# Setup and dense part in one phase, closing part as one stream of 16 staged groups

**Profile.** The page is one execution under the profiler, slowest core; times in us unless marked ns, Lnnn a source line. Parts: engine busy times, 40 slices in busy tenths (PEclk is TensorE's granted clock), DMA queues, the critical chain, the costliest instruction groups (busy, mean ns, idle before and its releaser), DMA issues. The chain is left out here.

```text
span 3661.5 us, 85875 instructions
## 1 busy us (share of the span) xinstructions
PE 3358.0 (92%) x24380; PEld 1840.6 (50%) x24380; DVE 1813.9 (50%) x3600; ACT 2309.2 (63%) x3252; POOL 1241.6 (34%) x1212
## 2 busy tenths in 40 slices
PE   4996999999999999999999999999999999999776
PEld 3663444444444444444444444444444444444565
DVE  4872444444444444444444444444444444444444
ACT  1443666667766767676767676766676766676222
POOL 1110333333333333333333333333333333333100
PEclk8997999999999999999999999999999999999888
DMA  3555999999999999999999999999999999999443
GB/s 111 179 185 198 365 370 375 375 375 374 372 374 376 378 373 378 374 372 373 373 372 378 375 372 374 377 377 375 374 372 372 375 375 374 375 373 383 132 103 92
DMA packets 468102, 1221.73 MB, mean 334 GB/s; under 512 B 92256, under 2 KB 176736, under 8 KB 468064
## 3 DMA queue, kind: packets, MB, share of 16 engines
q1 hardware_dynamic: 468064, 1221.26, 92.1%
HBM read 624.38 MB, written 596.65 MB: 333 GB/s over the span
## 5 line engine op out<-in xcount | busy, mean ns | idle before, releaser
L805 DVE CUSTOM_DVE_ANT_0 at_pos_in<-at_ps_con,at_pos_in 128x1024 f32<-128x1024 f32 x1024 | 1254.0, 1225 | 1580.2 <-PE at_ps_con L693 1435.2
L842 POOL TENSOR_SCALAR at_pos_in<-at_pos_in,at_neg_max 128x1024 f32<-128x1024 f32 x1024 | 1145.5, 1119 | 1903.4 <-DVE at_neg_max L805 1903.4
L773 ACT ACTIVATE at_pos_out<-at_ps_pos 128x1024 f32<-128x1024 f32 x1024 | 1048.8, 1024 | 599.1 <-PE at_ps_pos L693 599.1
L782 ACT ACTIVATE at_prob<-at_ps_turn 128x512 f32<-128x512 f32 x2048 | 1110.7, 596 | 362.7 <-PE at_ps_turn L716 362.7
L693 PE MATMUL at_ps_con<-at_right,at_left 32*128 32x512 f32 x4096 | 1156.1, 640 | 149.7 <-DVE at_neg_max L805 148.5
L716 PEld LDWEIGHTS at_ps_turn<-keep_ident,at_pos_in 128*128 128x128 f32 x8192 | 898.8, 143 | 625.8 <-issue 426.8
L693 PE MATMUL at_ps_pos<-at_right,at_left 32*128 32x512 f32 x4096 | 1163.6, 644 | 25.9 <-DMA at_right<-scratch_pos_rows 18.0
L716 PE MATMUL at_ps_turn<-keep_ident,at_pos_in 128*128 128x128 f32 x8192 | 1113.7, 279 | 0.6
L728 PE MATMUL at_ps_pv<-at_prob,at_v_aug 128*32 128x512 f32 x4096 | 545.3, 605 | 0.8 <-issue 0.8
L693 PEld LDWEIGHTS at_ps_con<-at_right,at_left 32*128 32x128 f32 x4096 | 308.0, 183 | 340.8 <-ACT at_pos_out L773 200.7
L739 PEld LDWEIGHTS at_ps_head<-keep_fold,at_head_T 128*128 128x128 f32 x2048 | 247.8, 191 | 195.7 <-DVE at_head_T L813 148.6
(11 more groups left out here) (85 smaller groups left out, 1328.8 us busy)
## 6 DMA issues: line engine op xcount, KB each, us to landing
scratch_scores<-at_pos_out SPq DMA_DIRECT2D x1024, 512.0 KB, 7.6
at_pos_in<-scratch_scores SPq DMA_DIRECT2D x1024, 512.0 KB, 7.7
at_left<-scratch_qk_rows SPq DMA_DIRECT2D x512, 64.0 KB, 5.3
scratch_qk_rows<-de_qk SPq DMA_DIRECT2D x48, 512.0 KB, 5.7
de_x<-in_L_attn_x_dram SPq DMA_DIRECT2D x16, 512.0 KB, 4.7
scratch_x<-de_x_bo SPq DMA_DIRECT2D x16, 512.0 KB, 3.2
scratch_values<-de_values SPq DMA_DIRECT2D x8, 1024.0 KB, 5.1
at_right<-scratch_pos_rows SPq DMA_DIRECT2D x256, 32.0 KB, 5.8
```

What stands on the lines that cost most here:

```text
L773: act.activation(pos_out[:, t.slot, :], ps_pos[:, :, :].rearrange("p a m -> p (a m)"), ACT.Copy)\
L782: act.activation(prob[t.t // QUAD % 2][:, 4 * n:4 * n + 4, k * P:(k + 1) * P], ps_turn[:, n, :].rearrange("p (j i) -> p j i", i=P), ACT.Exp)\
L805: dve.tensor_tensor_reduce(pos_in[:, t.slot, :], ps_con[:, :, :].rearrange("p a m -> p (a m)"), pos_in[:, t.slot, :], -SCALE, 3.0e38, ALU. ...
L842: pool.tensor_scalar(pos_in[:, t.slot, :], pos_in[:, t.slot, :], -1.0, neg_max[:, t.slot:t.slot + 1], ALU.mult, ALU.add).then_inc(shifted, 1)
```

**Old kernel.**

| what | value |
|---|---|
| time, median of 3 | 3663.93 us (3661.96 to 3669.22) |
| the profiled execution, its own time | 3663.37 us |
| its span in the profile | 3661.5 us |
| PE (TensorE matmul) busy | 3358.0 us, 92% |
| DVE (VectorE) busy | 1813.9 us, 50% |
| ACT (ScalarE) busy | 2309.2 us, 63% |
| POOL (GpSimd) busy | 1241.6 us, 34% |
| DMA queue, share of 16 engines | 92.1% |
| mean granted TensorE clock | 0.978 of full speed |

**Reference program.**

```python
def ffn(x):                                   # three products in a row, then tanh
    return tanh(x @ weight @ aux_weight1 @ aux_weight2 + bias)

def attn(x):                                  # B=8, S=1024, H=16, dh=16
    xn = layernorm(x) * ln_g + ln_b
    q, k, v = xn @ Wq + bq, xn @ Wk + bk, xn @ Wv + bv
    p = pe @ Wp
    score = (q + u_bias) @ k.T + relative_shift((q + v_bias) @ p.T)
    return softmax(score * dh**-0.5) @ v @ Wo + bo

x = x + 0.5 * ffn(layernorm(x))
x = x + attn(layernorm(x))
x = x + 0.5 * ffn(layernorm(x))
```

**Modification.** Setup and dense phase become one block. The loads are spread over two queues: SyncE loads `x`, the matrices of the stack and the position table, ScalarE the rest. They have semaphores of their own. The layer norm of the first groups is done while weights load, and the products that fold the weights stand between the steps of the dense pipeline; the position product comes at step -1, and ScalarE, no longer VectorE, copies it out of PSUM. The closing phase becomes one unrolled stream of 16 groups in stages, with rings of 3 to 5 buffers, one load of heads for each batch in place of two, and four PSUM tensors of two banks. Its VectorE program does the statistics of one group and the normalising of another, so that the inverse root is made in between. The attention phase is not changed.

```diff
 X_RING = 5
+BIAS_LOADS = 14
 
...
-def setup_phase(nc, keep, a):
+def front_phase(nc, keep, a):
...
         @block.sync
@@ -321,9 +164,23 @@
             def load(g):
                 sp.dma_start(x[g % X_RING][:, :, :], rows[:, g, :, :]).then_inc(x_in[g % X_RING], 16)
 
-            for g in range(X_RING):
-                load(g)
+            load(0)
+            for dst, src in ((w_ffn, "L0_ffn_weight"), (aux1, "L0_ffn_aux_weight1"), (aux2, "L0_ffn_aux_weight2")):
+                sp.dma_start(dst[:, :, :], chunks(a[src])).then_inc(ffn_in, 16)
+            load(1)
+            sp.dma_start(w_pos[:, :, :], chunks(a["L0_attn_Wp"])).then_inc(pos_w_in, 16)
+            sp.dma_start(pe_T[:, :, :], chunks(a["pe_T"])).then_inc(pos_w_in, 16)
+            load(2)
+            load(3)
+            load(4)
+            sp.wait_ge(zeroed, 1)
+            with nc.allow_non_contiguous_dma(reason="the zero column"):
+                sp.dma_start(a["scores"].rearrange("n (t p c) -> p (n t) c", p=P, c=PITCH)[:, :, 0], zeros[:, :])\
+                    .then_inc(score_zero, 16)
             for g in steps:
+                if g == 0:
+                    sp.wait_ge(pos_copied, 1)
+                    sp.dma_start(a["pos_rows"].rearrange("(c p) m -> p c m", p=P), pos[:, :, :]).then_inc(pos_out, 16)
                 if real(g - 1) and g % 2 == 0:
                     b = (g - 1) // 2
                     sp.wait_ge(v_copied, g)
...
@@ -342,6 +199,8 @@
                     if real(g + 2 + X_RING):
                         sp.wait_ge(x1_ready, g + 3)
                         load(g + 2 + X_RING)
+            sp.wait_ge(score_zero, 16)
+            sp.wait_ge(pos_out, 16)
             for k in range(2):
                 sp.wait_ge(x1_out[k], 16 * GROUPS // 2)
                 sp.wait_ge(qk_out[k], 16 * 3 * GROUPS // 2)
...
@@ -349,7 +208,62 @@
 
         @block.tensor
         def _(pe):
+            def turn_weights():
+                pe.wait_ge(ffn_in, 16 * 4)
+                for k, w in enumerate((w_ffn, aux1)):
+                    for c in range(C):
+                        for r in range(C):
+                            ins = pe.transpose(ps_qk[:, k, c * D + r * P:c * D + (r + 1) * P],
+                                               w[:, r, c * P:(c + 1) * P], keep["ident"][:, :])
+                ins.then_inc(w_turned, 1)
+
+            def second_third():
+                pe.wait_ge(w_copied, 1)
+                for r in range(C):
+                    for k in range(C):
+                        ins = pe.matmul(ps_qk[:, 2, r * D:(r + 1) * D], turned_w[:, 1, k, r * P:(r + 1) * P],
+                                        aux2[:, k, :], start=(k == 0), stop=(k == C - 1))
+                ins.then_inc(aux_mm, 1)
+
+            def biases():
+                pe.wait_ge(bias_in, 16 * BIAS_LOADS)
+                pe.wait_ge(ln_b_spread, 1)
+                for k in range(C):
+                    pe.matmul(ps_b[:, 0, 0:D], ln_b_rep[:, k, :], keep["wv"][:, k, :], start=(k == 0),
+                              stop=(k == C - 1))
+                for i, w in enumerate(("wq", "wk")):
+                    for c in range(C):
+                        for k in range(C):
+                            ins = pe.matmul(ps_b[:, 1, 2 * i + c:2 * i + c + 1], keep[w][:, k, c * P:(c + 1) * P],
+                                            cols[:, LN_B, k:k + 1], start=(k == 0), stop=(k == C - 1))
+                ins.then_inc(bias_mm, 1)
+
+            def whole_ffn():
+                pe.wait_ge(aux_copied, 1)
+                for r in range(C):
+                    for k in range(C):
+                        ins = pe.matmul(ps_qk[:, 3, r * D:(r + 1) * D], turned_w[:, 0, k, r * P:(r + 1) * P],
+                                        aux12[:, k, :], start=(k == 0), stop=(k == C - 1))
+                ins.then_inc(w3_mm, 1)
+
+            def positions():
+                pe.wait_ge(pos_w_in, 32)
+                pe.wait_ge(w3_copied, 1)
+                for c in range(C):
+                    for n in range(2):
+                        for k in range(C):
+                            ins = pe.matmul(ps_qk[:, 2 * c + n, :], w_pos[:, k, c * P:(c + 1) * P],
+                                            pe_T[:, k, n * 512:(n + 1) * 512], start=(k == 0), stop=(k == C - 1))
+                ins.then_inc(pos_mm, 1)
+
+            turn_weights()
+            biases()
+            second_third()
             for g in steps:
+                if g == -2:
+                    whole_ffn()
+                    pe.wait_ge(w3_copied, 1)
+                    pe.wait_ge(bq_k_ready, 1)
                 if real(g + 3):
                     pe.wait_ge(z1_ready, g + 4)
                     if real(g - 2):
...
@@ -371,6 +285,8 @@
                     elif real(g - 2):
                         pe.wait_ge(v_copied, g - 1)
                     rows_times(pe, ps_a, z2T[(g - 1) % 2], keep["wv"]).then_inc(v_mm, 1)
+                if g == -1:
+                    positions()
                 if real(g + 1):
                     pe.wait_ge(z2_ready, g + 2)
                     if real(g + 2):
...
@@ -381,7 +297,10 @@
                         .then_inc(turned2, 1)
                 if real(g):
                     pe.wait_ge(zT2, g + 1)
-                    if real(g - 1):
+                    if g == 0:
+                        pe.wait_ge(pos_copied, 1)
+                        pe.wait_ge(qkv_scaled, 1)
+                    else:
                         pe.wait_ge(q_copied, g)
                         pe.wait_ge(k_copied, g)
                     for i, w in enumerate(("wq", "wk")):
...
@@ -393,7 +312,27 @@
 
         @block.scalar
         def _(act):
+            act.dma_start(keep["ident"][:, :], a["ident"]).then_inc(ffn_in, 16)
+            with nc.allow_non_contiguous_dma(reason="vectors of 256 by feature"):
+                for k, v in ((LN_B, a["L0_attn_ln_b"]), (LN_G, a["L0_attn_ln_g"]), (BQ, a["L0_attn_bq"]),
+                             (BK, a["L0_attn_bk"]), (U, a["L0_attn_u_bias"].rearrange("h d -> (h d)")),
+                             (V, a["L0_attn_v_bias"].rearrange("h d -> (h d)"))):
+                    act.dma_start(cols[:, k, :], by_feature(v)).then_inc(bias_in, 16)
+            for name, src in (("wv", "L0_attn_Wv"), ("wq", "L0_attn_Wq"), ("wk", "L0_attn_Wk"), ("wo", "L0_attn_Wo")):
+                act.dma_start(keep[name][:, :, :], chunks(a[src])).then_inc(bias_in, 16)
+            for dst, src in ((keep["b_ffn"], "L0_ffn_bias"), (keep["bo"], "L0_attn_bo"), (bv_row, "L0_attn_bv")):
+                act.dma_start(dst[:, :], a[src].partition_broadcast(P)).then_inc(bias_in, 16)
+            act.dma_start(keep["fold"][:, :], a["fold"]).then_inc(bias_in, 16)
+            act.wait_ge(w_turned, 1)
+            act.activation(turned_w[:, :, :, :].rearrange("p k c n -> p k (c n)"), ps_qk[:, 0:2, :], ACT.Copy)\
+                .then_inc(w_copied, 1)
+            act.wait_ge(aux_mm, 1)
+            act.activation(aux12[:, :, :].rearrange("p c n -> p (c n)"), ps_qk[:, 2, :], ACT.Copy).then_inc(aux_copied, 1)
             for g in steps:
+                if g == -2:
+                    act.wait_ge(w3_mm, 1)
+                    act.activation(keep["w3"][:, :, :].rearrange("p c n -> p (c n)"), ps_qk[:, 3, :], ACT.Copy)\
+                        .then_inc(w3_copied, 1)
                 if real(g + 3):
                     act.wait_ge(turned1, g + 4)
                     if real(g + 1):
...
@@ -414,6 +353,10 @@
                 if real(g + 2):
                     act.wait_ge(biased, g + 3)
                     act.activation(act_in[g % 2][:, :, :], act_in[g % 2][:, :, :], ACT.Tanh).then_inc(tanhed, 1)
+                if g == -1:
+                    act.wait_ge(pos_mm, 1)
+                    act.activation(pos[:, :, :].rearrange("p c m -> p (c m)"),
+                                   ps_qk[:, :, :].rearrange("p b m -> p (b m)"), ACT.Copy).then_inc(pos_copied, 1)
                 if real(g + 1):
                     act.wait_ge(turned2, g + 2)
                     if real(g - 1):
...
@@ -491,7 +434,34 @@
+            def spread_ln_b():
+                dve.wait_ge(bias_in, 16 * BIAS_LOADS)
+                for c in range(C):
+                    ins = dve.tensor_copy(ln_b_rep[:, c, :], cols[:, LN_B, c:c + 1].to_broadcast([P, P]))
+                ins.then_inc(ln_b_spread, 1)
+
+            def biases():
+                dve.wait_ge(bias_mm, 1)
+                dve.tensor_tensor(keep["bv"][:, :], ps_b[:, 0, 0:D], bv_row[:, :], ALU.add)
+                dve.tensor_tensor(bq_k[:, :, :].rearrange("p i c -> p (i c)"), ps_b[:, 1, 0:4],
+                                  cols[:, BQ:BK + 1, :].rearrange("p i c -> p (i c)"), ALU.add).then_inc(bq_k_ready, 1)
+                dve.wait_ge(bq_k_ready, 1)
+                dve.tensor_tensor(keep["b_qk"][:, 0, :], bq_k[:, 0, :], cols[:, U, :], ALU.add)
```

(201 more changed lines are left out.)

198 lines of the change are left out of this document (14 added, 184 removed).

**Estimate beforehand.** The prediction left the attention (about 3080 us) untouched and took TensorE to bound the new closing stream. Front 24 us plus closing 67 us gave 91 us: 3663.9 - 91 = 3573 us, 3561 to 3590 in 8 of 10 cases.

**Effect.** Change in run time: -2.6%.

The changed kernel takes 3570.78 us (median of 4, 3566.95 to 3574.54) against 3666.36 us (median of 4, 3661.96 to 3669.22) of the kernel before: 95.6 us less, ratio 0.974 with an interval of 0.9723 to 0.9757. Its profiled execution has a span of 3568.8 us and a mean granted TensorE clock of 0.989.

What follows compares the result with a forecast made beforehand.

Steps and rivals of the forecast that it cites:

- The loop was the bound before: Closing phase before: 28 us per batch of two groups, set by the chain through TensorE and VectorE, neither alone.
- TensorE is the bound of the stream: New closing phase: TensorE sets 9.3 us a group in place of 14; phase 173 us, gain 67 us.
- The mis-sized term: Closing stream's full step: 16 turns 1.91 us plus 32 matmuls 7.17 us; 14 full steps take 130 us.
- The interlock of VectorE and TensorE: Closing stream, a likelier miss: VectorE's wait for products and TensorE's for the residual interlock, 10 us or more a group.
- its three terms: Front: first w3 product 27 us earlier, position product takes back about 3, TensorE full from there; gain 24 us.
- TensorE full from there on: Front: from the position product at step -1 on, TensorE is full in either version.
- late loads: Front, a likelier miss: loads land late behind 5 MB of prefetch, not at 16 us.
- The position product: Front: 7.8 us in the setup, moved to step -1 where TensorE idled 5.33 us; takes back about 3 us.
- a term 9.7 us too large: Front: the first product with w3 starts at about 26 us in place of 53.24, 27 us earlier.
- The rival, a slower attention: Attention runs 3% slower with its buffers elsewhere: 92 us more, 3665 us; chance 0.02 within 0.2%, 0.01 slower.

**Why the prediction was right, and where its terms were off.**

**The outcome and its cause.** The change took 95.6 us off 3666.4 us (3573 were forecast, 3570.8 measured). Most of it, 74.7 us in the trace, comes from the closing phase, which went from 239.7 to 165.0 us. Before, it was one serial loop for each batch of two groups: VectorE normalised both, TensorE turned them and multiplied by `w3`, VectorE and ScalarE made the output, and only then came the next batch's residual. Seven rounds of that loop in the trace before (us, PE, PEld, DVE, ACT and POOL busy with counts, granted clock, DMA share, GB/s):

```profile
3454.92:3650.74 195.82, 141.84 (x673) 121.62 (x672) 96.86 (x224) 52.45 (x54) 14.09 (x14) 0.84 0.39 102
```

A batch took 28.0 us, in which TensorE was busy for 20.3 us at a clock of 0.84. Now several groups are under way, and TensorE has work at all times: 8.65 us a group, 17.3 us a batch, busy 37.00 of 37 us at a clock of 1.00. So of the 10.7 us that a batch lost, 7.7 us were idle time of TensorE and about 3.0 us go with its lower clock. Over the phase this makes 85.6 us; 10.9 us of it go to a longer start and end of the stream (26.6 us beside the periods, 15.7 before). With the new closing phase alone the kernel took 3607.1 us where the kernel before took 3686.4 us.

**The loop was the bound before: right.** The forecast said that neither engine but the chain through both set the 28 us. In the kernel before, moving only VectorE's two waits for the inverse root (1.1 us each a batch) out of the loop took the closing phase from 239.7 to 218.3 us, and a round from 28.0 to 25.5 us. Had TensorE or the DMAs alone set the period, nothing would have changed.

**TensorE is the bound of the stream: right, its cost was set too high.** The forecast was 9.3 us a group, 173 us for the phase and 67 us gained; 8.65, 165.0 and 74.7 us were measured. To the first step with three stages it took 24.1 us (22 forecast), the 14 steps 117.9 us (130), the rest 22.9 us (21). The mis-sized term is the step: 7.17 us for 32 matmuls and 1.91 us for 16 turns were read as the length of each burst from its first start to its last end, and the last end is not waited for: the next burst starts before it. The chain of waits has 3.46 and 3.45 us for the products and 0.87 us for each eight turns. And the first and the last of the 14 steps are not full ones (5.8 and 7.8 us). The interlock of VectorE and TensorE that the forecast feared, at 10 us a group, did not come.

**What makes the stream possible.** With both closing products in one PSUM tensor, TensorE waits 1.41 us for each residual, a group takes 10.30 us and the phase 186.8 us, against 163.9 us with the new closing phase as it is on the same chip. With VectorE's layer norm in one go, both of its waits of 1.12 us are back, a group takes 9.25 us and the phase 177.8 us. With rings of 2, 2 and 4 buffers (heads, the stored residual rows, the rows after the residual) in place of 3, 4 and 5 the phase takes 163.6 us: the deep prefetch is not the cause. These costs can't be added to give the 74.7 us, as each was taken from the finished stream. The largest step, several groups under way in place of one batch, was not undone by itself; that it is the rest is read from the two traces. Nor was the one load of heads for each batch in place of two tried alone; in the loop before no engine waited for a load.

The Trainium skill, page "Perfetto Trace Analysis", section "Matmuls", advises that independent groups of matmuls rotate through different PSUM banks, so that one is emptied while the next runs. By that rule, the trace agrees: 1.41 us a group are lost where they share banks.

**The front: right in kind, its three terms off.** The forecast was 24 us gained, as 27 us for an earlier first product with `w3` less 3 us for the position product, with TensorE full from there on; 21.5 us were measured (first positional copy at 318.3 in place of 339.8 us). That product was put at 26 us and came at 35.99 us, 17.3 us earlier than before: the loads were taken to land at 16 us as before, and landed at 21.88 us, behind or beside 2.5 MB of x and 1.3 MB of position matrices. The forecast had named late loads as a likely miss. After them VectorE's spreading, TensorE's biases and two folding products still stood in a row. With all loads on one queue and the 14 in question ahead of most of x and the position matrices they landed at 18.77 us, and the first positional copy came 3.8 us earlier. So the gain does not come from the second queue. That it comes from the overlap is read from the traces: before, x was asked for only at 38.90 us, when the setup had ended, and the first norm began at 42.31 us; now it begins at 5.09 us.

The Trainium skill, page "DMA: Bandwidth & Descriptors", section "Issuing engines are not separate DMA queues", says that DMAs started by different engines run on the same 16 DMA engines, and that a second issuer saves issue time alone. By that rule, the trace agrees: with two issuers the last of the 14 loads was issued 1.45 us earlier and the data landed 3.1 us later, though the order of the loads differs as well.

**The position product: its cost was put too high.** It was to take back about 3 us in a gap of TensorE. It ran from 48.28 to 55.15 us and did hold TensorE up by 3.2 us there, beyond 50.74 + 1.22 = 51.96 us, when VectorE's bias would have let the next turn go. But TensorE does not set the pace of these steps; VectorE does. The three first biases came at 58.69, 69.78 and 80.94 us before and at 39.65, 50.74 and 62.02 us after: 11.1 to 11.3 us a step in both. TensorE waits for the third, so the 3.2 us are lost in that wait (4.33 us before, 1.41 us after). The lines before, then after:

```profile
69.78 1.22 DVE L452 TENSOR_TENSOR de_act_in<-de_ps_b,keep_b_ffn 128x1024 f32<-128x1024 f32 x1
...
80.94 1.22 DVE L452 TENSOR_TENSOR de_act_in<-de_ps_b,keep_b_ffn 128x1024 f32<-128x1024 f32 x1
...
82.31 1.94 PE L125 MATMUL de_ps_b<-keep_ident,de_z 128*128 128x128 f32 x8 [4.33 <-DVE de_act_in L452]
...
84.04 5.36 PE L390 MATMUL de_ps_qk<-de_z2T,keep_wq 128*128 128x512 f32 x8
```

```profile
50.74 1.22 DVE L395 TENSOR_TENSOR fr_act_in<-fr_ps_b,keep_b_ffn 128x1024 f32<-128x1024 f32 x1
...
62.02 1.22 DVE L395 TENSOR_TENSOR fr_act_in<-fr_ps_b,keep_b_ffn 128x1024 f32<-128x1024 f32 x1
...
63.39 1.07 PE L79 MATMUL fr_ps_b<-keep_ident,fr_z 128*128 128x128 f32 x8 [1.41 <-DVE fr_act_in L395]
64.29 3.60 PE L309 MATMUL fr_ps_qk<-fr_z2T,keep_wq 128*128 128x512 f32 x8
```

From the first bias to this turn it took 23.62 us before and 23.74 us after, so the position product cost 0.1 us. With all loads on one queue TensorE waited 2.98 us at the same place, and the stretch took 23.63 us. Nor is TensorE full from that product on, as the forecast had it: in both kernels it waits once more, for this third bias.

**What the forecast left out: the clock.** The product 17.3 us earlier less 0.1 us leaves 4.4 us of the 21.5. They are in three pieces of TensorE that ran at a lower clock before: the first `w3` product (5.45 us to its bias, 3.66 after), the turn behind the third bias (1.73 us to the next start, 0.90 after) and the first product with `Wq` (5.20 and 3.44 us), 1.8 + 0.8 + 1.8 = 4.4 us. The windows of these pieces before, then after (columns as above):

```profile
53.24:58.69 5.45, 5.41 (x17) 4.14 (x16) 0.17 (x1) 1.02 (x1) 1.01 (x1) 0.67 0.00 0
82.31:89.24 6.93, 6.93 (x16) 3.91 (x17) 5.86 (x17) 1.97 (x2) 1.91 (x1) 0.62 0.05 17
```

```profile
35.99:39.65 3.66, 3.62 (x18) 2.86 (x16) 0.00 (x0) 1.02 (x1) 0.00 (x0) 1.00 0.00 0
63.39:67.73 4.34, 4.34 (x17) 2.43 (x17) 4.17 (x15) 1.97 (x2) 0.00 (x0) 1.00 0.39 159
```

Before, TensorE had done little ahead of the first window, and had stood idle for 5.33 and 4.33 us ahead of the second; after, it had folded the weights ahead of the first, and the position product and shorter waits (1.23 and 1.41 us) stand ahead of the second. That this is why the clock stayed up was not tried by itself.

**Where luck helped.** In the front a term 9.7 us too large met two that were 2.9 and 4.4 us too small, so 24 us came out as 21.5. Over the whole kernel the closing phase gave 7.7 us more than forecast, the front 2.5 us less, and the attention took 3.5 us more. The number is nearer than its terms.

**The rival, a slower attention.** A slower attention was named as the way to end without a gain. It took 3082.0 us before and 3085.5 us after, 0.1% more, where 3% would have been needed to cancel the gain.

**What to carry to other kernels.**

Where no engine is busy all of a phase, follow one round of it: if the engines take turns in a closed loop, any microsecond off the loop counts, and the larger gain is to have several rounds under way until one engine has no gap. Size the result by that engine's work from start to start, not by the length of its bursts. Before work moved into a gap is charged to an engine, see whether that engine sets the pace there: here 6.9 us of TensorE's work moved into a stretch that VectorE paced cost 0.1 us. Then check each shared buffer that this engine fills: here one shared PSUM tensor would have cost 23 of the 75 us, and shorter SBUF rings nothing.

**What the runs showed of the hardware that was not expected.**

The same closing phase and the same front took nearly the same time in the first comparison and on the two chips of the experiments (165.0 and 163.6 to 163.9 us; first positional copy at 318.3 and 318.5 to 319.9 us). The attention, in which the DMA engines are busy all of the time, took 3082.0 and 3085.5 us in the first comparison, 3102.4 to 3109.2 us on one of the two chips and 3107.2 and 3114.0 us on the other. What makes this difference was not tried.
